# Layer projections as three single-pass products of split float32 parts, in an eight-core sandwich of attention and six local layers

### Which function is being tuned?

```python
def ffn_reference(x, ...):                      # DIM 128, DEPTH 6, HEADS 16, DIM_HEAD 64, WINDOW 32, INNER 1024
...
    def attn_layer(x, Wqkv, qs, ksc, Wo):
        qkv = x @ Wqkv                          # 128 -> 3072
        q, k, v = jnp.split(qkv, 3, -1)
        ...
        q = l2norm(q) * qs
        k = l2norm(k) * ksc
        ...
        q = q * cos * scale + rotate_half(q) * sin * scale
        k = k * cos * inv + rotate_half(k) * sin * inv
        out = local_attention(q, k, v)          # windows of 32 see themselves and the window before
        ...
        return out @ Wo

    def ffn_layer(x, g, bln, W1, b1, W2, b2):
        ...                                     # layer norm over features
        hg = xn @ W1 + b1
        a, gate = jnp.split(hg, 2, -1)
        return a * jax.nn.gelu(gate, approximate=False) @ W2 + b2

    for i in range(DEPTH):
        x = attn_layer(shift_tokens(x), Wqkv[i], q_scale[i], k_scale[i], Wo[i]) + x
        x = ffn_layer(shift_tokens(x), ln_g[i], ln_b[i], W1[i], b1[i], W2[i], b2[i]) + x
    return x

x = x + _layernorm(global_attention(_layernorm(x)))
x = x + _layernorm(ffn_reference(_layernorm(x), ...))
```

### Which lines change?

Each of the six float32 projections of an item becomes three products of float32r parts: high X with high W, high X with low W, low X with high W, all accumulated in one bank. The weights of a layer now come in six pieces of 128x512, staged in a single buffer; ScalarE writes the high part of each piece and GpSimd subtracts it for the low part, 30 pieces in all for layers 1 to 5. GpSimd does both for layer 0, during the global attention. VectorE writes the new X twice, first rounded (`XH`), then in full, and GpSimd subtracts for `XL`. The low term of an item's first projection is put behind the transposes of the probabilities. On TensorE the first half of the weighted values moves from between `raw` 1 and `raw` 2 to behind `raw` 2, beside the second half; on VectorE the second rotation now comes ahead of reading the first half of the outputs. The other loads are cut in halves, and some tiles of the global attention share memory.

```diff
+WPIECES = 3 * INNER // UW
+TRIO = WPIECES // 2
+PIECES = UNITS + tuple(range(NUN, WPIECES))
...
             act.wait_ge(xt_ready, 2)
-            nc.scalar.activation(X0[0:64, 0:T], rawb[0:64, 0, 0:T], ACT.Copy)
-            nc.scalar.activation(X0[64:P, 1:1 + T], rawb[64:P, 0, 0:T], ACT.Copy).then_inc(xt_copied, 1)
+            act.wait_ge(x_zeroed, 5)
+            nc.scalar.activation(XH0[0:64, 0:T], rawb[0:64, 0, 0:T], ACT.Copy)
+            nc.scalar.activation(XH0[64:P, 1:1 + T], rawb[64:P, 0, 0:T], ACT.Copy).then_inc(xt_copied, 1)
...
+def piece(j):
+    return slice(UW * PIECES[j], UW * PIECES[j] + UW)
+
+def load_trio(sp, stage, w_qkv, w_in, w_split, l, t):
+    if l:
+        sp.wait_ge(w_split, WPIECES * (l - 1) + TRIO * t + TRIO)
+    for j in range(TRIO * t, TRIO * t + TRIO):
+        sp.dma_start(stage[:, j, :], w_qkv[l, :, piece(j)]).then_inc(w_in[t], 16)
...
-                if h == 1 and l + 2 < DEPTH:
-                    sp.dma_start(w[:, l % 2, :], w_qkv[l + 2]).then_inc(w_in[l % 2], 16)
+                if l + 2 < DEPTH:
+                    load_trio(sp, stage, w_qkv, w_in, w_split, l + 2, h)
...
+            def split_weights(n):
+                l, j = n // WPIECES + 1, n % WPIECES
+                if 0 <= n < WPIECES * (DEPTH - 1):
+                    pool.wait_ge(w_high, WPIECES * l + j + 1)
+                    nc.gpsimd.tensor_tensor(w_lo[l % 2][:, piece(j)], stage[:, j, :], w_hi[l % 2][:, piece(j)].bitcast(F32),
+                                            ALU.subtract).then_inc(w_split, 1)
+
+            def split_x(s):
+                if s < ITEMS - TT:
+                    i, h = s // 2 % 2, s % 2
+                    pool.wait_ge(x_ready, s + 1)
+                    cols = slice(P * h, P * h + P + 1)
+                    nc.gpsimd.tensor_tensor(XL[:, 1 - i, cols], X[:, 1 - i, cols], XH[:, 1 - i, cols].bitcast(F32), ALU.subtract).then_inc(xl_ready, 1)
...
                     next_rotation(s - 1)
+                split_weights(TRIO * s)
+                split_weights(TRIO * s + 1)
+                if 2 <= s < ITEMS + 2:
+                    split_x(s - 2)
                 if s < ITEMS:
                     add_turned(s, 0)
+                split_weights(TRIO * s + 2)
...
+            def high_weights(n):
+                l, j = n // WPIECES + 1, n % WPIECES
+                if 0 <= n < WPIECES * (DEPTH - 1):
+                    act.wait_ge(w_in[j // TRIO], 16 * TRIO * (l + 1))
...
+                    nc.scalar.activation(w_hi[l % 2][:, piece(j)], stage[:, j, :], ACT.Copy).then_inc(w_high, 1)
...
                     square(s - 1, 1)
+                high_weights(TRIO * s - 1)
                 if 2 <= s < ITEMS + 2:
                     copy_pT(s - 2, 1)
...
                     copy_oT(s - 2, 1)
+                high_weights(TRIO * s)
+                high_weights(TRIO * s + 1)
...
+                if s < ITEMS - TT:
+                    nc.vector.scalar_tensor_tensor(XH[LO, 1 - i, at(h)], y2_ps[LO, :], fpar[LO, i, 2:3], Xm[LO, i, at(h)], ALU.add, ALU.add)
+                    nc.vector.scalar_tensor_tensor(XH[HI, 1 - i, late(h)], y2_ps[HI, :], fpar[HI, i, 2:3], Xm[HI, i, late(h)],
+                                                   ALU.add, ALU.add).then_inc(xh_ready, 1)
...
                     floor_norms(s - 1, 0)
+                if 1 <= s <= ITEMS:
+                    rotate(s - 1, 1)
                 if 2 <= s < ITEMS + 2:
                     take_o(s - 2, 0)
-                if 1 <= s <= ITEMS:
-                    rotate(s - 1, 1)
-                if 2 <= s < ITEMS + 2:
                     take_o(s - 2, 1)
...
+            def high_terms(bank, s, cols):
+                i, h = s // 2 % 2, s % 2
+                mm(bank, XH[:, i, at(h)], w_hi[i][:, cols], start=True, stop=False)
+                mm(bank, XH[:, i, at(h)], w_lo[i][:, cols], start=False, stop=False)
+
+            def low_term(bank, s, cols):
+                i, h = s // 2 % 2, s % 2
+                need(pe, xl_ready, s - 1)
+                return mm(bank, XL[:, i, at(h)], w_hi[i][:, cols], start=False, stop=True)
+
+            def finish_raw(s):
+                low_term(rawb[:, 0, :], s, piece(0)).then_inc(raw_ready, 1)
+
             def raw(s, u):
...
                 if u == 0:
-                    pe.wait_ge(w_in[l % 2], 16 * (l // 2 + 1))
-                    need(pe, x_ready, s - 1)
+                    need(pe, xh_ready, s - 1)
...
-                mm(rawb[:, u % 2, :], X[:, l % 2, at(s % 2)], w[:, l % 2, UW * UNITS[u]:UW * UNITS[u] + UW], start=True, stop=True).then_inc(raw_ready, 1)
+                high_terms(rawb[:, u % 2, :], s, piece(u))
+                if u:
+                    low_term(rawb[:, u % 2, :], s, piece(u)).then_inc(raw_ready, 1)
...
                     transpose_probs(s - 1, 0)
                 if s < ITEMS:
+                    finish_raw(s)
                     raw(s, 1)
                 if 1 <= s <= ITEMS:
-                    weigh_values(s - 1, 0)
                     transpose_probs(s - 1, 1)
...
                     raw(s, 2)
                 if 1 <= s <= ITEMS:
+                    weigh_values(s - 1, 0)
                     weigh_values(s - 1, 1)
                     transpose_o(s - 1, 0)
...
+        def split_first(pool, j):
+            pool.wait_ge(loaded[0][j // TRIO], 16 * TRIO)
+            nc.gpsimd.tensor_copy(w_hi0[:, piece(j)], stage[:, j, :]).then_inc(w_high, 1)
+            pool.wait_ge(w_high, j + 1)
+            nc.gpsimd.tensor_tensor(w_lo0[:, piece(j)], stage[:, j, :], w_hi0[:, piece(j)].bitcast(F32), ALU.subtract).then_inc(w_split, 1)
```

More of the change, by code:

```diff
@@ L98, in guess_roots, with build_global @@
     nc.scalar.activation(stat[:, 20:22], stat[:, 22:24], ACT.Exp, scale=-0.5).then_inc(guessed, 1)
-def build_global(nc, x1, X0, idf, idb, x, g_qk, g_v, g_bits, g_out, g_tr, g_trw, g_scal, bit_eye, g_low, g_mask, ident,
-                 prefetch, prepare):
+def build_global(nc, x1, X0, XH0, XL0, x_zeroed, idf, idb, x, g_qk, g_v, g_bits, g_out, g_tr, g_trw, g_scal, bit_eye, g_low, g_mask, ident,
+                 prefetch, prepare, split_first):
     ctx = ExitStack()
@@ L138, in build_global @@
         nmx = sb("nmx", [P, GC, 4, TT])
-        oh = sb("oh", [P, GC, T])
+        oh = wqk_in[:].rearrange("p (q t) k -> p q (t k)", q=GC)
         oinv = sb("oinv", [P, GC, TT, 4])
@@ L147, in build_global @@
         eye = sb("eye", [KB, P])
-        zeros = sb("zeros", [KB, 2 * GC * P])
-        mix_in = sb("mix_in", [KB, 2 * GC * P])
+        zeros = pr[:].rearrange("p b h k -> p (b h k)")[0:KB, 0:2 * GC * P]
+        mix_in = pT[:].rearrange("p b h k -> p (b h k)")[0:KB, 0:2 * GC * P]
         mix_hi = sb("mix_hi", [KB, 2 * GC * P], F32R)
@@ L184, in by_entry @@
         def by_entry(t):
-            return t[:].rearrange("p (h e) -> p h e", h=GH)[:, :, 0:KB]
+            return t.rearrange("p (h e) -> p h e", h=GH)[:, :, 0:KB]
         def by_copy(t, e):
@@ L228, in _ @@
             nc.gpsimd.memset(X0[0:64, T:1 + T], 0.0)
-            nc.gpsimd.memset(mix_in[:], 0.0)
+            nc.gpsimd.memset(mix_in, 0.0)
             nc.gpsimd.memset(val[:, :, :, GD:32], 0.0).then_inc(cleared, 1)
@@ L239, in _ @@
             nc.gpsimd.tensor_tensor(wbits_l[:], wbits_in[:], wbits_h[:].bitcast(F32), ALU.subtract).then_inc(w_split, 1)
-            nc.gpsimd.memset(zeros[:], 0.0).then_inc(cleared, 1)
+            nc.gpsimd.memset(zeros, 0.0).then_inc(cleared, 1)
             pool.wait_ge(cleared, 3)
-            nc.gpsimd.tensor_copy(mix[:], zeros[:]).then_inc(cleared, 1)
+            nc.gpsimd.tensor_copy(mix[:], zeros).then_inc(cleared, 1)
             pool.wait_ge(id_loaded, 16)
@@ L245, in _ @@
             prepare(pool)
+            for j in range(WPIECES):
+                pool.wait_ge(scaled, 1 + j)
+                split_first(pool, j)
         @block.scalar
@@ L313, in _ @@
             act.wait_ge(mix_full, 1)
-            nc.scalar.activation(by_entry(mix_hi), by_entry(mix_in), ACT.Copy).then_inc(mix_high, 1)
+            nc.scalar.activation(by_entry(mix_hi[:]), by_entry(mix_in), ACT.Copy).then_inc(mix_high, 1)
             project(BITS)
@@ L395, in split_mixture @@
                 dve.wait_ge(cleared, 4)
-                nc.vector.scalar_tensor_tensor(by_entry(mix), by_entry(mix_hi).bitcast(F32), low_rows[0:KB, 2:3], by_entry(mix_in),
+                nc.vector.scalar_tensor_tensor(by_entry(mix[:]), by_entry(mix_hi[:]).bitcast(F32), low_rows[0:KB, 2:3], by_entry(mix_in),
                                                ALU.mult, ALU.add).then_inc(mix_ready, 1)
@@ L490, in _ @@
             token_norm(nc, step, x1[:], xin[:], stat, norm_var, norm_guessed, 3).then_inc(normed, 1)
+            dve.wait_ge(xt_ready, 2)
+            dve.wait_ge(x_zeroed, 5)
+            nc.vector.tensor_copy(X0[0:64, 0:T], rawb[0:64, 1, 0:T])
+            nc.vector.tensor_copy(X0[64:P, 1:1 + T], rawb[64:P, 1, 0:T])
+            dve.wait_ge(xt_copied, 3)
```

(94 more changed lines are left out.)

### What does the profiler show before the change?

The page is one execution under the profiler, slowest core; times in us unless marked ns, Lnnn a source line. Parts: engine busy times, 40 slices in busy tenths (PEclk is TensorE's granted clock), DMA queues, the critical chain, the costliest instruction groups (busy, mean ns, idle before and its releaser), DMA issues.

```text
span 335.5 us, 10709 instructions; the slowest of 8 cores (330.1 to 335.5 us)
## 1 busy us (share of the span) xinstructions
PE 297.2 (89%) x4383; PEld 205.0 (61%) x4383; DVE 243.6 (73%) x552; ACT 210.8 (63%) x434; POOL 135.4 (40%) x182
## 2 busy tenths in 40 slices
PE   7787997887999999999999999998999999998762
PEld 2565654334577666666766667765777766666652
DVE  2765774493797979879698896977869798796223
ACT  5637765234567596775858668495685967758250
POOL 3910000066272653715556174643646437154000
PEclk9855559898999999999999999999999999999965
DMA  4897000001007014070231603225042200102000
GB/s 105 203 322 244 2 0 2 0 0 50 5 1 237 20 51 135 2 253 3 71 115 34 223 3 112 74 65 189 3 122 66 65 2 2 50 3 66 4 0 16
DMA packets 8622, 24.49 MB, mean 73 GB/s; under 512 B 2067, under 2 KB 4542, under 8 KB 7806
## 3 DMA queue, kind: packets, MB, share of 16 engines
q1 hardware_dynamic: 7920, 23.58, 22.7%
q10 hardware_dynamic: 654, 0.22, 0.3%
HBM read 18.08 MB, written 0.13 MB: 54 GB/s over the span
## 4 chain that ended last, share of the span: by engine, by line
PE 40%; ACT 20%; DVE 11%; issue 6%; DMA 2%; POOL 1%; SPq 0%; ACTq 0%; DVEq 0%; POOLq 0%
PE rawb L1092 9%; PE tb L1162 6%; PE attn L1106 4%; ACT L856 4%; DVE cs L963 4%; ACT V L870 4%; PE attn L1143 3%; PE attn L1122 3%; DVE nrm L968 3%; PE tb L1183 3%; PE tb L1191 3%; PE attn L1151 2%; ACT kT L864 2%; DMA Vs<-V 2%; PE tb L1167 2%
## 5 line engine op out<-in xcount | busy, mean ns | idle before, releaser
L793 POOL TENSOR_TENSOR part<-cs 128x256 f32<-128x256 f32 x48 | 34.9, 726 | 136.1 <-DVE cs L963 136.1
L963 DVE TENSOR_TENSOR cs<-rawb,rots 128x1024 f32<-128x1024 f32 x48 | 58.6, 1220 | 7.5 <-ACT sq L831 7.2
L800 POOL TENSOR_TENSOR part<-part,nrm 128x512 f32<-128x512 f32 x48 | 49.5, 1042 | 28.2 <-DVE nrm L983 26.3
L1092 PE MATMUL rawb<-w,X 128*128 128x512 f32 x96 | 51.8, 623 | 3.0 <-DVE cs L963 1.9
L831 ACT ACTIVATE sq<-rawb 128x512 f32<-128x512 f32 x48 | 28.5, 593 | 19.0 <-PE rawb L1092 19.0
L794 POOL TENSOR_TENSOR part<-cs 128x256 f32<-128x256 f32 x48 | 35.0, 730 | 0.0
L1143 PEld LDWEIGHTS attn<-Vs,pT 64*32 64x32 f32 x768 | 22.8, 106 | 18.8 <-ACT pT L879 18.8
L968 DVE TENSOR_REDUCE nrm<-sq 128x16 f32<-128x1024 f32 x24 | 29.1, 1214 | 2.4 <-ACT sq L831 2.4
L1106 PE MATMUL attn<-idf,part 128*128 128x128 f32 x192 | 28.7, 280 | 2.0 <-POOL part L800 2.0
L1097 PE MATMUL rawb<-w,X 128*128 128x512 f32 x48 | 25.8, 619 | 5.1 <-DVE cs L963 5.1
L1122 PEld LDWEIGHTS attn<-kT,qT 64*32 64x32 f32 x1536 | 23.2, 109 | 11.3 <-issue 9.1
(11 more groups left out here) (204 smaller groups left out, 601.6 us busy)
## 6 DMA issues: line engine op xcount, KB each, us to landing
w<-w_qkv_dram SPq DMA_DIRECT2D x6, 1536.0 KB, 9.7
Vs<-V SPq DMA_DIRECT2D x12, 390.0 KB, 3.6
wo<-w_o_dram SPq DMA_DIRECT2D x6, 512.0 KB, 4.2
w<-w_dram SPq DMA_DIRECT2D x6, 384.0 KB, 4.9
w<-w_dram SPq DMA_DIRECT2D x6, 192.0 KB, 3.8
Vs<-V SPq DMA_DIRECT2D x6, 130.0 KB, 3.8
g_wqk_in<-g_qk_dram SPq DMA_DIRECT2D x2, 256.0 KB, 4.7
qks<-qk_scale_dram SPq DMA_DIRECT2D x1, 384.0 KB, 5.6
```

Of the source, the lines that this page charges most:

```text
L793: nc.gpsimd.tensor_tensor(dst[:, :, 0, :], c[:, :, 0, :], t[:, :, 1, :], ALU.add)
L800: nc.gpsimd.tensor_tensor(p3, p3, nrm[:, 2, UH * u:UH * u + UH].unsqueeze(2).to_broadcast([P, UH, HD]), ALU.mult).then_inc(scaled, 1)
L963: nc.vector.tensor_tensor(dst, src, tab, ALU.mult).then_inc(turned, 1)
L1092: mm(rawb[:, u % 2, :], X[:, l % 2, at(s % 2)], w[:, l % 2, UW * UNITS[u]:UW * UNITS[u] + UW], start=True, stop=True).then_inc(raw_ready, 1)
```

### What were the times without the change?

| | before |
|---|---|
| time, median of 3 runs | 338.48 us (338.17 to 342.56) |
| profiled execution, its own time | 337.29 us |
| span of the profiled core (5) | 335.5 us |
| TensorE busy | 297.2 us, 89% |
| VectorE busy | 243.6 us, 73% |
| ScalarE busy | 210.8 us, 63% |
| GpSimd busy | 135.4 us, 40% |
| chain that ended last, by engine | TensorE 40%, ScalarE 20%, VectorE 11%, issue 6%, DMA 2%, GpSimd 1% |

### Faster or slower?

The edit cost 3.9% of the run time.

| | before | after |
|---|---|---|
| time, median | 338.47 us (338.17 to 342.56, 4 runs) | 350.87 us (350.53 to 352.35, 4 runs) |
| ratio to before | | 1.0386, 95% interval 1.0333 to 1.044 |
| span of the profiled core (5) | 335.5 us | 350.1 us |

The account below looks back on a forecast made before the run. TensorE's work and VectorE's unbroken run were taken to bound the loop nearly equally. Per item, 1.3 us won less 1.0 to 1.4 us, times 12, plus 1 us: -3 to +2 us; forecast 336.5 us, range 327 to 344 us.

Parts of the forecast that it names:

- TensorE's saving: Projections on TensorE: three new products cost 0.64 us against 0.85 us for two old records; 72 projections save 15 us.
- What bounds the items: Layer loop, about 20 us per item: TensorE by amount of work (19.3 us busy) and VectorE by unbroken run nearly close it.
- The strongest way named for the other side: Layer loop: TensorE's work really sets the period, over half of 15 us is kept, about 329 us; no separate chance given.
- The second writing of X: VectorE writes XH ahead of X, twice 0.36 us; centring and second half of the probabilities start about 0.45 us later.
- The detour by the low part of X: A further GpSimd step for X's low part moves the first rotation from 188.1 to about 188.5 us.
- The joint weighing: All weighing behind the third projection: VectorE reads the outputs' second half 0.5 to 1 us later, against 0.4 us won.
- The change of blocks: At the change of blocks, outside the per-item sum: about 1 us more, once.
- The step that failed: Weight preparation in the layers: 30 copies and 30 subtractions fall into idle stretches of ScalarE and GpSimd.

### Why was the prediction wrong?

The prediction was 336.5 us in a range of 327 to 344 us; the time was 350.9 us, against 338.5 us before. Point by point:

**The main cause.** VectorE's small flooring of the squared norms (a maximum of 128x16 elements) is held until GpSimd's subtraction for a piece of low weights ends: 1.30 us beside one of 1.28 us, where it took 0.17 us before. GpSimd's subtraction comes straight behind two additions that the first rotation releases, and VectorE's flooring behind the sum of squares, which waits 0.21 us for ScalarE's second square; so by the rows the flooring starts 0.01 us behind the subtraction. The kernel before had the same distances from the end of the rotation (flooring at 1.47 us, end of the second addition at 1.48 us) and nothing behind the additions. The second cause is that the first projection of the item now waits for the low part of X, which pushes squares and rotation back by 0.6 us. With this wait taken away (the projection used the high part of X in place of the low part) the sum no longer waited for the squares: with all of GpSimd's weight work kept, the flooring started 0.18 us ahead of the subtraction, took 0.24 us, and the kernel took 338.4 us: the whole loss was gone. With only the flooring taken out it took 341.8 us, and with only that subtraction cut to 8 columns in eight items 345.2 us. Per item: 21.75 us in the changed kernel, 20.7 us with the subtraction cut, 20.05 us without the detour; so about 1.05 us is the hold-up and 0.65 us the detour's own delay. Against the 20.2 us of the kernel before, the detour alone leaves an item 0.5 us longer, and without both the item is only 0.1 us shorter.

The Trainium skill, "SBUF — State Buffer", section "Who interferes with whom", says that GpSimd shares a pair of ports with VectorE, that a `tensor_scalar` can enter a mode that needs it, and that "whoever issues first gets the shared pair for the whole instruction; the other fully blocks". The trace agrees: the flooring is a TENSOR_SCALAR and ends with the subtraction when it comes second (1.30 us), and is not held when it comes first (0.24 us).

**TensorE's saving.** It was forecast that three products save 0.21 us in each of 72 projections, 15 us of TensorE's work. The saving is there, but smaller: TensorE's next instruction starts 0.86 us after an old projection and 0.78 us after a new one, or 0.69 us (three times the 0.23 us between products) where the first follows straight on another product. That is 0.08 to 0.17 us each, 6 to 12 us in all by this estimate. That the busy time fell by 15.1 us (297.2 to 282.1) is in part luck: with the old order of the weighing put back it was 290.4 us, only 6.8 us below the kernel before.

**What bounds the items.** That VectorE's run closes the loop as much as TensorE does was right, and VectorE's counts for more. In the kernel without the wait for the low part of X, leaving out the flooring, 0.24 us of VectorE's time, shortened most items by 0.27 us; leaving out instead the products with the low weights, 72 products of 0.23 us or 1.4 us of TensorE's time per item, shortened most items by 0.23 us, and the time was 337.9 us against 338.4 us, the same within the noise. The strongest way named for the other side, that TensorE's amount of work sets the period (about 329 us), is refuted by this last run. The expected gain went into idle time of TensorE: the transposes of the outputs wait 13.6 us for VectorE over the run, and those of the probabilities 12.7 us for ScalarE, where TensorE was idle for 1.0 and 0.5 us ahead of them before. Part of that is the hold-up and the detour; without the wait for the low part of X it is still 5.7 and 9.2 us.

```profile
L1244 PE MATMUL attn<-idf,O 128*128 128x128 f32 x96 | 15.4, 284 | 13.6 <-DVE O L1071 13.6
L1223 PE MATMUL attn<-idf,pr 128*128 128x128 f32 x96 | 15.7, 286 | 12.7 <-ACT pr L934 12.7
```

These rows are of the profile's costliest groups after the change (busy us, mean ns of one, idle us before it and its releaser). The same two groups before:

```profile
L1151 PE MATMUL attn<-idf,O 128*128 128x128 f32 x96 | 15.3, 280 | 1.0 <-issue 0.5 <-DVE O L999 0.5
L1130 PE MATMUL attn<-idf,pr 128*128 128x128 f32 x96 | 15.1, 280 | 0.5 <-ACT pr L874 0.5
```

**The second writing of X.** VectorE's maximum of the scores was forecast to start 0.45 us later. Counted from the second half of the first write of the new X, it starts at 1.14 us in the changed kernel (192.52 to 193.66) and at 0.60 us in the kernel before (185.77 to 186.37). That is 0.54 us later, nearly as forecast.

**The detour by the low part of X.** A shift of the first rotation by 0.4 us was forecast; 0.61 us was measured (1.85 to 2.46 us from the item's first projection). The mechanism was right and the size too small: with the subtraction cut, items took 20.7 us, and 20.05 us without the detour, so it cost 0.65 us an item, and TensorE's saving didn't make up for it. The kernel with the subtraction cut in eight items, and so with little of the hold-up left, took 345.2 us, still just above the stated range.

**The joint weighing.** It was forecast to bring the second half of the outputs 0.5 to 1 us later. It doesn't. Counted from the second half of the first write of the new X, this reading starts at 7.30 us in the kernel before, at 7.34 us with the joint weighing and no wait for the low part of X, and at 9.03 us in the changed kernel with either order. The 1.73 us between them are about the held flooring (1.13 us longer) and the detour (0.61 us). With the old order put back the kernel took 352.7 us, no less than the 350.9 us. That was tried with the hold-up in place; without it, VectorE waits for the joint weighing (0.73 us in one item), and what the old order would give there is open.

**The change of blocks.** The 1 us forecast for it isn't seen: the sum of squares of the second item starts at 88.11 us before and 88.15 us after.

**The step that failed** is the sentence that the 30 weight copies and 30 subtractions fall into idle stretches of ScalarE and GpSimd, so that they cost nothing. They cost about 1.05 us in each of nine items. Per item the sum gave 0.3 us less to 0.1 us more; measured were 1.6 us more, this hold-up and the detour. The step asked whether GpSimd had time, and it had. It didn't ask which of VectorE's instructions would run beside it. The trace before held two warnings. At its first place the flooring started just as GpSimd's second addition ended, the addition behind which the subtraction was put (190.78 and 190.79 us). And the second flooring of an item took 0.74 us beside an addition by GpSimd of 0.72 us, where the same instruction took 0.17 us at its first place.

```profile
197.45 0.72 POOL L794 TENSOR_TENSOR part<-cs 128x256 f32<-128x256 f32 x1
...
197.46 0.74 DVE L975 TENSOR_SCALAR nrm<-nrm 128x16 f32<-128x16 f32 x1
```

Another small VectorE instruction of that kernel was held the same way, a SCALAR_TENSOR_TENSOR of 128x16 elements at 193.88 us: 0.59 us, to the end of GpSimd's addition beside it, where the same line took 0.17 us at 199.58 us.

### What carries over to other kernels?

Work that moves to GpSimd isn't free because GpSimd is idle: look for VectorE instructions that will run beside it, and among them for small ones whose durations scatter in the trace before (here 0.17 and 0.74 us for the same shape). A hold-up of this kind hangs on who starts first, so two tenths of a us elsewhere (here a wait for the squares of 0.21 us) decide it in every turn of the loop; this also means that an edit aimed at one cause can take away another, and only the run with both edits tells how far their worths overlap. And before paying for less work on the busiest engine, take some of its work away and time that: leaving out 72 further products changed the time by 0.5 us, within the noise.

### What did the runs show that was not expected?

- Two parts of one change can't be priced one by one when they meet in a race: taking out the flooring gave 9.1 us and taking away the wait for the low part of X 12.5 us, and both together 16.2 us.
- The joint weighing, 128 pairs of weight load and product in a row, takes 2.04 us in most items and 3.2 to 3.4 us in four, in three of them with a gap of about 1 us in which TensorE waits for nothing that the profile shows:

```profile
287.77 0.24 PE L1236 MATMUL attn<-Vs,pT 64*32 64x65 f32 x1 [1.10 <-issue]
```

In the changed kernel this costs nothing, as such an item is as long as the others (21.8 us from 196.88 on, with a gap of 0.95 us at 199.62). With neither the flooring nor the wait for the low part of X, three items take 20.8 to 20.9 us and seven 19.8 us, and the three are those with such a gap (0.8 to 1.1 us). That the gaps are what makes them longer wasn't tried, nor what the gaps come from; gaps of 0.37 and 1.65 us in the weighing stand in the kernel before too, the second in an item of 21.3 us.
